# Message layers with output-major edge weights, biases written to PSUM by ScalarE, and overlapped joins between the stages

### What is the reference?

```python
h = gelu(edge_attr @ kW1 + kb1); h = gelu(h @ kW2 + kb2)
w = (h @ kW3 + kb3).reshape(-1, 16, 16)
for i in range(4):
    msg = einsum('ei,eio->eo', nodes[src], w)
    agg = segment_sum(msg, dst, num_segments=n) * inv_deg
    nodes = gelu(agg + nodes @ root_W[i] + root_b[i])
```

### Which lines change?

The columns of kW3 and kb3 are laid out output-major (o, i) once at the start, so that `prod` holds the 16 inputs of an output side by side. ScalarE copies the bias of pairs 4 to 12 into PSUM (`bias_out`), and TensorE keeps those of pairs 0 to 3; ScalarE's mask instructions become a generator whose steps go between these copies. Ten instead of eight columns are picked. At the joins, index rows, pick indices and the first masks are made before the stage's table is ready, the dense products go group by group behind their transposes, the table is split by fewer VectorE instructions, and in the relation layers the node table is written first, while `ysb` is evicted a PSUM bank at a time (four banks) and stored in five pieces. Buffers move in the arena to allow it. The core of the diff:

```diff
-PICK.update({f"nnconv{i}": (8, 2) for i in range(DEPTH)})
+PICK.update({f"nnconv{i}": (10, 2) for i in range(DEPTH)})
...
+OWN_BIAS = (0, 1, 2, 3)
+ACT_BIAS = [i for i in range(PAIRS) if i not in OWN_BIAS]
...
+        TABLE_PIECE = 5
+        Y_BANKS = (2, 3, 6, 7)
...
+                if st:
+                    gb = gather_base(st)
+                    for s in range(2):
+                        sp.wait_ge(gathered[s], gb[s])
+                        sp.dma_start(index[:, s, :], idx_v[:, s, :]).then_inc(index_loaded[s], 16)
+                    sp.wait_ge(hot_made, NEAR * NCH * st)
+                    for s in range(2):
+                        load_pick(s, s)
+                    if name == "rgcn1":
+                        sp.wait_ge(relhot_stored, 16)
+                        sp.dma_start(rel_hots.rearrange("p a b -> p (a b)"), rel_hot).then_inc(relhot_loaded, 16)
                 sp.wait_ge(table_ready, st + 1)
                 if kind == "weighted":
-                    w = 256 if C == 32 else 128
-                    sp.wait_ge(y_taken, NT * (st - 5))
-                    sp.dma_start(tables[st].rearrange("(p t r) c -> p (t r c)", t=NT, r=REL),
-                                 ysb[:, :, 0:w].rearrange("p t c -> p t c")).then_inc(table_written, 16)
+                    if C == 32:
+                        sp.dma_start(table16.rearrange("(p t) c -> p t c", t=NT), X[:, :, :]).then_inc(table_written, 16)
...
+                if kind == "weighted":
+                    w = 256 if C == 32 else 128
+                    rel_v = tables[st].rearrange("(p t r) c -> p t (r c)", t=NT, r=REL)
+                    for t0 in range(0, NT, TABLE_PIECE):
+                        t1 = t0 + TABLE_PIECE
+                        sp.wait_ge(y_taken, y_before(st) + (t1 - 1) // (512 // w) + 1)
+                        sp.dma_start(rel_v[:, t0:t1, :], ysb[:, t0:t1, 0:w]).then_inc(rel_written, 16)
...
+                        yield
                     if near:
                         act.wait_ge(off_made, k * NEAR + (NEAR * NCH * (st - 2) + near))
                         nc.scalar.activation(hot[s][:, near - 1, 0:m * P], far_off[(near - 1) % 2][:, 0:m * P], ACT.Relu,
                                              bias=1.0, scale=-1.0).then_inc(hot_made, 1)
+                        yield
...
+            def first_hots(st):
+                for k in range(2):
+                    for _ in hots(st, k, k):
+                        pass
+
+            act.wait_ge(lanes_made, 1)
+            first_hots(2)
...
-                def chunk(k, s):
-                    if not known(k) or k + 2 < NCH:
-                        hots(st, k + 2, s)
-
+                def rows_out(k, s):
                     o = scanned_rows[s].rearrange("p a b -> p (a b)")[:, 0:CH * 16].rearrange("p (u c) -> p u c", c=16)
                     so = scan_out.rearrange("p a b -> p (a b)")[:, 0:16 * (CH + 1)].rearrange("p (c u) -> p c u", u=CH + 1)
                     act.wait_ge(scanned, k + (NCH * st + 1))
                     act.wait_ge(stored[s], half(k) * 16 + 16 * ((HALF + 1) if s == 0 else HALF) * st)
                     nc.scalar.activation(o, so[:, :, 1:CH + 1].rearrange("p c u -> p u c"), ACT.Copy).then_inc(rows_scanned, 1)
-                act.wait_ge(lanes_made, 1)
-                hots(st, 0, 0)
-                hots(st, 1, 1)
+                def bias_out(k, s, i):
+                    q = k * PAIRS + i
+                    act.wait_ge(prod_done, q + (NCH * PAIRS * d + 1 - ago(W_RING, s, i)))
+                    nc.scalar.activation(ps[:, W_BANKS[ring(W_RING, s, i)], :], bias_rows[:, :, :].rearrange("p a b -> p (a b)"),
+                                         ACT.Copy).then_inc(bias_in, 1)
+
+                def chunk(k, s):
+                    ahead = hots(st, k + 2, s) if not known(k) or k + 2 < NCH else iter(())
+                    next(ahead, None)
+                    for n, i in enumerate(ACT_BIAS):
+                        bias_out(k, s, i)
+                        if n == 3 and (not known(k) or k >= 1):
+                            rows_out(k - 1, 1 - s)
+                        else:
+                            next(ahead, None)
+                    for _ in ahead:
+                        pass
+
                 over_chunks(act, chunk)
+                rows_out(NCH - 1, 0)
+                if d + 1 < DEPTH:
+                    first_hots(st + 1)
...
-                for t in range(NT):
-                    act.wait_ge(y_ready, NT * n + t + 1)
-                    nc.scalar.activation(ysb[:, t, 0:w], ps[0:NP, 2 + t % 2, 0:w], ACT.Copy).then_inc(y_taken, 1)
+                if n:
+                    act.wait_ge(rel_written, 16 * (NT // TABLE_PIECE))
+                per = 512 // w
+                for q, t0 in enumerate(range(0, NT, per)):
+                    num = min(per, NT - t0)
+                    act.wait_ge(y_ready, y_before(6 + n) + q + 1)
+                    nc.scalar.activation(ysb[:, t0:t0 + num, 0:w],
+                                         ps[0:NP, Y_BANKS[q % 4], 0:num * w].rearrange("p (t c) -> p t c", c=w), ACT.Copy)\
...
-                for g in range(NG):
+
+                def turn(g):
                     if NG * d + g >= 2:
                         pe.wait_ge(featT_ready, NG * d + g - 1)
                     for j in range(min(GROUP, NT - g * GROUP)):
                         m = nc.tensor.transpose(ps[0:cin, g % 2, j * NP:(j + 1) * NP],
                                                 src_t[:, g * GROUP + j, 0:cin], ident[0:NP, 0:NP])
                     m.then_inc(transposed, 1)
-                pe.wait_ge(featT_ready, NG * (d + 1))
-                for W, width, bank in products:
-                    for t in range(NT):
-                        m = nc.tensor.matmul(dense_out(bank, width, t), featT[0:cin, t * NP:(t + 1) * NP], W,
-                                             start=True, stop=True)
+
+                def product(g):
+                    pe.wait_ge(featT_ready, NG * d + g + 1)
+                    for W, width, bank in products:
+                        for t in range(g * GROUP, min((g + 1) * GROUP, NT)):
+                            m = nc.tensor.matmul(dense_out(bank, width, t), featT[0:cin, t * NP:(t + 1) * NP], W,
+                                                 start=True, stop=True)
+                    return m
+
+                if d in REL_W:
+                    for g in range(NG):
+                        turn(g)
+                    W, width = REL_W[d]
+                    per = 512 // width
+                    base = y_before(d - 1)
+                    for q, t0 in enumerate(range(0, NT, per)):
+                        t1 = min(t0 + per, NT)
+                        pe.wait_ge(featT_ready, NG * d + (t1 - 1) // GROUP + 1)
+                        if q >= 4:
+                            pe.wait_ge(y_taken, base + q - 3)
+                        for t in range(t0, t1):
+                            mm = nc.tensor.matmul(ps[0:NP, Y_BANKS[q % 4], (t - t0) * width:(t - t0 + 1) * width],
+                                                  featT[0:cin, t * NP:(t + 1) * NP], W, start=True, stop=True)
+                        mm.then_inc(y_ready, 1)
+                    for g in range(NG):
+                        m = product(g)
+                    m.then_inc(dense_done, 1)
+                    pe.wait_ge(y_taken, base + -(-NT // per))
+                    return
+                for g in range(NG + 1):
+                    if g < NG:
+                        turn(g)
+                    if g:
+                        m = product(g - 1)
                 m.then_inc(dense_done, 1)
-                if d in REL_W:
-                    n = d - 7
-                    W, width = REL_W[d]
-                    for t in range(NT):
-                        if NT * n + t >= 2:
-                            pe.wait_ge(y_taken, NT * n + t - 1)
-                        nc.tensor.matmul(ps[0:NP, 2 + t % 2, 0:width], featT[0:cin, t * NP:(t + 1) * NP], W,
-                                         start=True, stop=True).then_inc(y_ready, 1)
             def picks(st, k, s):
...
+                        if i in OWN_BIAS:
+                            if not known(q) or q0 + q >= before:
+                                pe.wait_ge(prod_done, q + (q0 + 1 - before))
+                            nc.tensor.matmul(ps[:, b, :], ones3[:, :], kb3w[:, :, :].rearrange("p a b -> p (a b)"),
+                                             start=True, stop=False, skip_group_check=True)
+                        else:
+                            pe.wait_ge(bias_in, k * len(ACT_BIAS) + (NCH * len(ACT_BIAS) * d + ACT_BIAS.index(i) + 1))
...
-                            third(k * PAIRS + i, W_BANKS[ring(W_RING, s, i)], s, i)
-                            if 2 <= i < 2 + len(tiles):
-                                tiles[i - 2]()
+                            third(k, k * PAIRS + i, W_BANKS[ring(W_RING, s, i)], s, i)
```

(122 more changed lines are left out.)

34 lines of the change are left out of this document (7 added, 27 removed).

### What does the profiler show before the change?

The page is one execution under the profiler, slowest core; times in us unless marked ns, Lnnn a source line. Parts: engine busy times, 40 slices in busy tenths (PEclk is TensorE's granted clock), DMA queues, the critical chain, the costliest instruction groups (busy, mean ns, idle before and its releaser), DMA issues.

```text
span 8471.0 us, 149167 instructions
## 1 busy us (share of the span) xinstructions
PE 6718.8 (79%) x53013; PEld 4571.6 (54%) x53013; DVE 6622.0 (78%) x10347; ACT 2174.4 (26%) x3078; POOL 5801.5 (68%) x5403
## 2 busy tenths in 40 slices
PE   0499699799889979997999588757758888888882
PEld 0366599566656656665666377656643333333330
DVE  4644388599879978996999466435549999999998
ACT  0266100344344424443444100000001111111110
POOL 1377577677677757775777377757767777777771
PEclk9999799799989989998999676667769999999996
DMA  3255222233233323332333122111113444444443
GB/s 130 71 159 157 62 69 66 72 100 100 79 91 100 100 70 99 100 100 70 100 100 100 43 53 53 43 36 30 30 21 137 168 160 176 173 159 172 176 164 111
DMA packets 374993, 846.52 MB, mean 100 GB/s; under 512 B 184683, under 2 KB 290431, under 8 KB 337716
## 3 DMA queue, kind: packets, MB, share of 16 engines
q1 hardware_dynamic: 199569, 726.00, 23.9%
q0 software_dynamic: 170800, 65.55, 6.8%
q10 hardware_dynamic: 4464, 52.82, 1.5%
HBM read 387.54 MB, written 456.18 MB: 100 GB/s over the span
## 4 chain that ended last, share of the span: by engine, by line
issue 34%; DVE 33%; POOL 22%; DMA 5%; PE 4%; DVEq 1%; SPq 0%; ACT 0%; POOLq 0%
POOL arena L675 19%; DVE arena L1545 7%; DVE arena L1706 4%; DVE arena L1735 4%; DVE arena L1538 3%; POOL arena L688 3%; DVE arena L1749 3%; PE ps L961 2%; DVE arena L1726 2%; DVE arena L1580 2%; DVE arena L1446 1%; DMA arena<-dst_rows,arena 1%; DVE arena L1453 1%; DVE arena L1695 1%; DMA arena<-table,index 1%
## 5 line engine op out<-in xcount | busy, mean ns | idle before, releaser
L675 POOL DMA_INDIRECT arena<-table,index x3007 | 2975.3, 989 | 1167.6 <-issue 832.1
L961 PE MATMUL ps<-arena 128*128 128x80 bf16 (+1 forms) x37200 | 2070.7, 218 | 238.1 <-DVE arena L1420 130.8
L961 PEld LDWEIGHTS ps<-arena 128*128 128x128 bf16 x37200 | 1976.5, 103 | 434.1 <-issue 240.1
L1000 PE MATMUL ps<-kW3s,arena 128*128 128x256 f32 x6448 | 1832.4, 407 | 0.0
L707 POOL DMA_INDIRECT arena<-table,index x806 | 1421.0, 1763 | 294.5 <-issue 248.8
L1545 DVE TENSOR_REDUCE arena<-arena 128x32 f32<-128x512 f32 x1612 | 1610.8, 1005 | 0.0
L1000 PEld LDWEIGHTS ps<-kW3s,arena 128*128 128x128 f32 x6448 | 1097.3, 190 | 452.3 <-issue 367.4
L675 POOL DMA_INDIRECT arena<-rel,index x961 | 1010.9, 1052 | 448.2 <-issue 279.3
L1145 PE MATMUL ps<-arena 128*128 128x512 f32 x1612 | 858.4, 690 | 343.0 <-DVE arena L1695 288.4
L1538 DVE TENSOR_TENSOR arena<-ps,arena 128x512 f32<-128x512 f32 x1612 | 1078.9, 676 | 43.8 <-DMA arena<-table,index 37.7
L1145 PEld LDWEIGHTS ps<-arena 128*128 128x128 f32 x1612 | 348.6, 223 | 842.1 <-issue 436.9
(11 more groups left out here) (295 smaller groups left out, 5933.0 us busy)
## 6 DMA issues: line engine op xcount, KB each, us to landing
arena<-h_dram SPq DMA_DIRECT2D x124, 1664.0 KB
sum_rows<-arena SPq DMA_DIRECT2D x62, 3328.0 KB, 10.5
peak_rows<-arena SPq DMA_DIRECT2D x62, 1664.0 KB, 17.1
arena<-table,index POOLq DMA_INDIRECT x3813, 5.6
h_dram<-arena ACTq DMA_DIRECT2D x31, 1664.0 KB
sums<-arena SPq DMA_DIRECT2D x186, 208.0 KB
arena<-pick_index SPq DMA_DIRECT2D x124, 256.0 KB
sums<-arena SPq DMA_DIRECT2D x62, 416.0 KB
```

The source lines that it names most:

```text
L675: nc.gpsimd.indirect_dma_start(r[:, u * C:(u + 1) * C], None, tables[st], bass.IndirectOffsetOnAxis(index[:, s, u:u + 1], 0))\
L961: mm = nc.tensor.matmul(to, hot[s][:, near, c * P:(c + 1) * P], part[:, near, :], start=(near == 0 and q == 0), stop=(near == NEAR - 1 and ...
L1000: m = nc.tensor.matmul(ps[:, b, j * CC:(j + 1) * CC], h2s[s][:, (2 * i + j) * P:(2 * i + j + 1) * P], kW3s[:, :], start=False, stop=(j == ...
```

### How long did it take before?

| | before |
|---|---|
| median of 3 runs | 8469.91 us (8466.94 to 8473.24) |
| profiled execution | 8472.77 us, its span 8471.0 us |
| mean granted TensorE clock | 0.884 |
| TensorE busy | 6718.8 us (79%) |
| VectorE busy | 6622.0 us (78%) |
| GpSimd busy | 5801.5 us (68%) |
| ScalarE busy | 2174.4 us (26%) |

### What did the forecast say?

GpSimd, VectorE and TensorE were taken as nearly full together before, with ScalarE in the loop after. From 8470 us, 90 us for chunks and 130 us for joins were subtracted: 8250 us, range 8110 to 8380 us.

### What happened to the run time?

| | before | after |
|---|---|---|
| median | 8469.18 us (4 runs) | 8141.98 us (8137.05 to 8143.69, 4 runs) |
| span of the profiled execution | 8471.0 us | 8139.4 us |
| mean granted TensorE clock | 0.884 | 0.887 |
| TensorE, VectorE, GpSimd, ScalarE busy | 79%, 78%, 68%, 26% | 80%, 76%, 68%, 37% |

The account below looks back on a forecast made before the run.

Parts of the forecast that it names:

- The contiguous reduce: VectorE, message layers: output-major weights make the 1004 ns reduce contiguous, about 0.7 us; 0.3 us less a pair, 4 us a chunk.
- ScalarE in the loop: Message-layer chunk: ScalarE's masks, about 1.35 us each, and nine queued bias copies, about 0.6 us each, keep it at 22.5 us.
- the 20 to 21 us of a single engine: Message-layer chunk: time in which each engine alone could finish after the change; not expected to be reached.
- The step that failed: Steady message-layer chunks: from about 23.2 to 22.5 us, 0.7 us times 124 chunks, about 90 us.
- The row from the first product to the last bias: Message-layer chunk, product of pair 0 to bias of pair 12: nine copies, seven masks, one row copy, about 15.5 us.
- The rest of the loop: Message-layer chunk: weights and product of pair 12, two reduces, masking of picks, scan, next product 0; about 7 us.
- The joins: Joins between message layers, relation layers and earlier joins together: about 130 us saved.
- Joins between message layers: Making the first masks earlier, while VectorE works 3.6 of 20 us, saves some 12 us at each of three.
- Relation layers: All engines stand still 20 us during the table store; storing in pieces behind larger evictions saves about 30 us in each of two.
- Earlier joins: Joins ahead of the message layers: some 35 us saved.
- The other side: Message-layer chunk: bias copies of 1 us holding every pair give 26 us, kernel about 8690 us; chance of slower 0.05.

### Why the total fell in its range, and which of its terms were off

Busy time of 300 us in the first message layer, before and after (stretch, length, PE, PEld, DVE, ACT, POOL, PEclk, DMA share, GB/s):

```profile
1700.00:2000.00 300.00, 288.60 (x2400) 197.24 (x2399) 296.96 (x427) 146.41 (x143) 232.86 (x259) 1.00 0.35 101
1700.00:2000.00 300.00, 287.57 (x2836) 216.73 (x2835) 269.27 (x457) 245.25 (x276) 220.77 (x249) 1.00 0.36 111
```

- **The main cause.** In the four message layers VectorE and GpSimd were full together, and TensorE nearly: in 300 us VectorE was busy 297 us, GpSimd's gathers with the gaps ahead of them took 296, TensorE 289. The change took work from all three, and the four layers went from 2873.6 to 2657.8 us, 216 of the 332 us by which the profiled executions differ. Each part was necessary: in the kernel after, putting back the strided reduce alone cost 245 us (8386.9, VectorE 297 of 300 us busy), eight instead of ten picked columns alone 154 us (8295.9, rows of gathers awaited), all biases on TensorE alone 206 us (8348.1, TensorE 299.97 of 300). Undoing all three, and with them the places of the pick products, cost 225 us (8366.9), not the 605 us of the sum: the three are alternatives for what holds the chunk, not terms to add. It is even 20 us less than undoing the order alone. VectorE is full in both (297 of 300 us), and ten picked columns give it more to do: masking and reducing the picks takes 0.35 us more a chunk than with eight, and the middle chunks took 23.61 us against 23.21.
- **The contiguous reduce.** It was forecast at about 0.7 us by scaling a contiguous reduce of 320 values (464 ns), and measured 677 ns against 1004 ns with a step of 16 values between the summands; the output and the number of values are the same. In "SBUF — State Buffer", section "Door 1: The DMA port swizzle (why `[64,N]` ≈ `[32,N]`)", the Trainium skill describes 16-byte lines, four fp32 values, past which a strided access pays. By that rule a step of 64 bytes pays at each value, and the trace agrees that such a step costs: 327 ns over 512 values.
- **ScalarE in the loop.** That the chunk would not fall to the 20 to 21 us of a single engine, since ScalarE's copies queue among its masks, was right. With the masks cut to half their columns, and TensorE's work unchanged, the kernel took 8051.6 us, 90 us less; with a third of the pick products taken from TensorE it took 8145.6 us, no less. After the change ScalarE is busy 82% of that stretch and TensorE 96%, yet the engine with more idle time sets the pace, because its work lies in one row between two waits. "Perfetto Trace Analysis", section "Identifying the Most-Contended Engine", of the Trainium skill warns that the share of busy time of TensorE's products is no good measure of how close it is to roofline. The trace agrees so far that the 96% did not make TensorE the limit: it could lose 22 us of 300 with no product more or fewer.
- **The step that failed: 22.5 us a chunk, 90 us in all.** A chunk in the middle of a layer took 21.76 us, and the layers gave 216 us, over twice the term. The row from the first product to the last bias was put at about 15.5 us by adding durations; it takes 14.15 us, although the copies (0.58 us) and masks (1.35 and 1.26 us) came out as estimated. ScalarE's instructions start before the one ahead has ended: a copy starts at 1754.70 and ends at 1755.30, the mask behind it starts at 1755.24. Some 0.06 to 0.1 us at each of 17 instructions is the missing 1.3 us. The rest of the loop, put at about 7 us, took 7.2 to 8.2, 7.6 on average. The next product 0 ended 7.4 us after the last copy on average; the load of the pick indices, which the forecast left out, runs beside this and, with the mask behind it, ended last after 57 of 104 chunks. So a middle chunk gained 1.45 us, not 0.7, 151 us in all. The other 65 us lie in the first two and the last three chunks of each layer, which the forecast counted like any other: the first two went from 51.8 to 44.0 us, the last three from 62.9 to 54.6. In the last two ScalarE has no masks left to make; what shortens the first two was not tried.
- **The joins: 130 us forecast, about 116 measured, near by luck, since its parts were off both ways.** Joins between message layers: 12 us each forecast, 8.8 measured. The masks are made early as foreseen, but the first picks now wait for TensorE's dense products, and begin at 2308.44 us, 5.6 us after VectorE has split the table. From the first transpose to the last dense product went 14.4 us before and 17.0 us after (2291.52 to 2308.51 us), in each of the three joins. The granted clock accounts for most of it: before, it rose to the 2.4 GHz level for 3.4 us (2359.75 to 2363.16 us), after 5 us of transposes one behind the other, and 22 of the 50 products started 109 ns apart in it; the other 28, and all 50 after, where transposes and products alternate, ran at the 1.2 GHz level, 210 ns apart. That is 2.2 of the 2.6 us. Relation layers: 60 us forecast; behind the last message layer 79.9 us went, and GpSimd's waits ahead of the two layers' gathers lost 32.7 and 38.1 us. Earlier joins: 35 us forecast, 9.4 measured; this was the worst of the parts, and no row was read for it. The joins alone, with the chunks as before, brought 102 us.
- **The total.** The kernel took 8142 us against 8250 forecast, 32 us above the lower end of the range of 8110 to 8380 us: the mechanism held, but the gain of 327 us was half as large again as the 220 us summed.
- **The other side.** That bias copies of 1 us would stretch the chunk to 26 us did not come: a copy of 512 values into PSUM takes 581 ns.

### What carries over to other kernels?

Where several engines are full in the same stretch, a change is worth what the last of them gives up: take work from all, and test by undoing one part at a time: the bias copies and the ten columns without the new order were a loss of 20 us here. When work moves to an idle engine, write down the loop of waits that it enters, with the DMA loads that run beside it, not its busy share. Sum such a row from start to start of its instructions, not from their durations.

### What was not expected of the hardware?

Gathers: 0.97 us busy and about 0.3 us of unexplained idle ahead of each add to a fixed cost: the two filled 295 to 296 of 300 us in the kernel before, with eight picked columns, with the joins alone and with the shortened masks. The gap stays where GpSimd is not full: with the input-major order back it waited 36.6 us elsewhere, and 62.6 us over 204 gathers still went into it. TensorE's granted clock fell where it waited: with eight picked columns it was idle for 3.8 to 5.2 us nine times in the stretch, ahead of the weight products, and within each of these waits the clock fell from the 2.4 to the 1.2 GHz level for 3.4 or 6.8 us. So the mean was 0.94, and the weight products took 425 ns instead of 405. Why the clock did not rise during the dense products after the change, as it did before, is open.
